# Two-layer cross attention: the normalised context is transposed through DRAM and VectorE instead of TensorE

## The chip, the core and the metric

One NeuronCore of a Trainium2 chip runs the kernel. The metric is the device time of one execution in microseconds (us), from the core's own clock; lower is better. Everything is in float32. TensorE (PE) multiplies, VectorE (DVE), ScalarE (ACT) and GpSimd (POOL) do the rest, and SyncE (SP) issues every DMA.

## What is computed

There are 16 samples of x and a context of 256 rows by 512 columns each. The first layer adds to x a product of projections; the second is a 16-head attention of its result to the layer-normalised context. The part that the change touches is the layer norm of the context, which feeds K and V:

```python
g_x = _conv1x1(g_w, g_b, x_2).transpose(0, 2, 1)          # layer 0, x_2 is the context
theta_x = _conv1x1(theta_w, theta_b, x).transpose(0, 2, 1)
phi_x = _conv1x1(phi_w, phi_b, x_2)
W = einsum('bnc,bcm->bnm', theta_x, phi_x) / 512
y = einsum('bnm,bmc->bnc', W, g_x).transpose(0, 2, 1)
x = batchnorm(_conv1x1(w_w, w_b, y)) + x

a = _layer_norm(audio_kv, ln_gamma, ln_beta)              # layer 1, audio_kv is the context
Q = heads(x @ Wq.T);  K = heads(a @ Wk.T);  V = heads(a @ Wv.T)
attn = softmax(Q @ K.T * 32**-0.5)
x = x + tanh(gate) * (merge(attn @ V) @ Wo.T)
```

## The kernel before

The weights stay in SBUF. The work is staged in **turns**, written as `turn(cb, nb, pb)` on each engine: in one turn sample `cb` is attended and written out, sample `nb` (the next) is projected to Q, K and V and its scores' maxima are found, and sample `pb` (the one after) is loaded, cast, normalised and multiplied by the phi/g weights. The calls are `turn(None, 0, 1)` (the first turn), `turn(0, 1, 2)`, a hardware loop for the samples 1 to 13, `turn(14, 15, None)` and `turn(15, None, None)`. So 14 turns have all three parts; they are the steady turns. The order on each engine is written out by hand, and semaphores (`after(engine, semaphore, sample, count)`) tie the engines together.

Most products are made with high and low parts: an operand is split into a value rounded to fp32r (`..H`, "high") and its remainder (`..L`, "low"), and three of the four part products are summed (`product`, L916).

What matters at the end of a turn, engine by engine:

- TensorE goes through `scores(n)` for the heads 0 to 15 of sample `nb` (L1042). Between them lie V's and the output's matmuls, at n = 11 and 12 the phi/g products of `pb`, at n = 13 `a_transposed` (eight 128x128 transposes of the normalised context into the banks D0 and D1, L925), at n = 14 `theta`. Behind `scores(15)` come output matmuls, then the transposition of the second eight heads' maxima (`maxima_transposed(1)`, L1056), which waits for all 16 maxima, more output matmuls, and in the next turn `scores_t` (L1079), `m_product` (L975, waits for `mL_done` and `pgL_done`) and `k_tile` (waits for `aL_done`).
- Scores go to the PSUM banks D0, D1, ST0, ST1 in turn for n below 10, and then to ST0 and ST1 alternately, since D0 and D1 are given to `a_transposed`. Each bank is free again when its maximum is taken.
- VectorE takes a maximum per head (`maximum(n)`, L809), with `final(0)` (the residual sum of the output, L829), `maxima_rows(0)` (L816, L818) and the two halves of `phi_g_high` (an eviction with bias, L653, and a cast, L659) between them. Behind the last maximum come `a_low` (L678), `maxima_rows(1)`, `theta_low` (L647) and `final(1)`. In the next turn it takes the M product from PSUM (L774).
- ScalarE copies heads into the stacked operands `kst` and `qst` (`k_move`, `q_move`, L541), evicts V (`values`), makes the high parts of context and x (`c_high` L451, `x_high` L446), normalises the context in place in `cin` in two steps of two pieces each (`normalise`, L459 and L464), evicts the transposed context with gamma and beta as a 32-bit tile `a32` and casts it (`a_transposed_out`, L480 and L486), and evicts theta.
- POOL makes the low parts (`c_low` L370, `x_low` L365, `phi_g_low` L384, `out_low` L399), adds halves of the exponentials (L420) and computes rstd (`make_rstd`, L361). In the first turn `cut_low` splits the big weights, the last of them wo (L393, behind `x_low`).
- SP issues, in one queue, the stacks' DMAs (L255, L262), the copies of the maxima's rows (L329), the output (L333), and the loads of context (L242, behind `aT_full`) and x.

`a32` is also used as `o32`, the attended values of sample `cb`, and `pg32` holds the phi/g products in 32 bits.

## Time and profile before

| | |
|---|---|
| median of 3 runs | 771.36 us (771.35 to 771.58) |
| profiled execution | 771.48 us |
| its span on the profile | 769.6 us |
| mean granted TensorE clock | 0.995 of full speed |
| a steady turn (distance of the M products' evictions, 294.31 to 340.16) | 45.85 us |
| instructions in the span | 17826 |

The span runs from the first to the last instruction that the profiler recorded; 1.9 us of the execution lie around it. Times below are us from the span's start. The page gives each engine's busy share, the chain of waits that ended last, and groups of instructions by source line; timelines list one engine's instructions in order with the idle time ahead of each in square brackets and what ended it. A timeline merges neighbouring instructions of one kind (x2, x12). A matmul's end is modelled, so TensorE's pieces are best read from the chain, where each starts when the one before it ends.

### The profile page before, as it was taken

The page shows a single profiled execution, that of the slowest core. Times are in us where ns is not written, and L with a number is a line of the kernel's source. Part 1 is how long each engine was busy: PE and PEld are TensorE (multiplying, and loading weights), DVE is VectorE, ACT ScalarE, POOL GpSimd, SP SyncE. Part 2 cuts the span into 40 slices and gives each one's busy share as a digit, 9 for nine tenths or more (in the row PEclk, how much of TensorE's full clock was granted, in tenths as well). Part 3 has the DMA queues.
Part 4 walks back from the last instruction along what each step waited for, and adds up shares of the span by engine and source line. Part 5 has one row for each costly group of instructions (what it writes and reads, how often), then busy time and mean ns, then how long its engine had stood idle before and what let it go on. Part 6 is the DMA issues. An engine that isn't in the chain of part 4 may idle for free.

```text
span 769.6 us, 17826 instructions
## 1 busy us (share of the span) xinstructions
PE 752.9 (98%) x6024; PEld 642.4 (83%) x6024; DVE 587.5 (76%) x1016; ACT 517.6 (67%) x870; POOL 355.6 (46%) x363
## 2 busy tenths in 40 slices
PE   6988999999999999999999999999999999999998
PEld 6877888888889888888888889888888888889875
DVE  7667777867878687777968778787787968787686
ACT  5576867667585766867667585776758677586733
POOL 4354455445445453455455445553444545445501
PEclk9999999999999999999999999999999999999999
DMA  8341513224141332413224142322513134150221
GB/s 272 93 114 41 127 57 87 54 69 123 56 110 49 94 79 69 123 56 89 49 74 118 56 123 61 85 63 69 123 56 96 43 88 105 63 130 30 58 56 56
DMA packets 33686, 64.73 MB, mean 84 GB/s; under 512 B 7410, under 2 KB 9090, under 8 KB 31618
## 3 DMA queue, kind: packets, MB, share of 16 engines
q1 hardware_dynamic: 33666, 64.46, 30.8%
q8 instruction: 12, 0.20, 0.1%
q14 instruction: 8, 0.07, 0.0%
HBM read 21.90 MB, written 8.40 MB: 39 GB/s over the span
## 4 chain that ended last, share of the span: by engine, by line
PE 91%; DVE 3%; DMA 2%; ACT 1%; SPq 1%; issue 1%; ACTq 0%; DVEq 0%
PE D L916 23%; PE C L916 22%; PE E L916 11%; PE ST L1079 8%; PE PV L1103 8%; PE ST L1042 5%; PE PV L1113 3%; PE D L1042 3%; PE PV L975 2%; PE C L1000 2%; PE D L925 2%; DMA qst<-qst 1%; SPq L255 1%; PE PV L1056 1%; ACT kst L541 1%
## 5 line engine op out<-in xcount | busy, mean ns | idle before, releaser
L420 POOL TENSOR_TENSOR pts<-pt 128x256 f32<-128x256 f32 x240 | 174.9, 742 | 216.8 <-ACT pt L515 142.6
L515 ACT ACTIVATE pt<-ST 128x512 f32<-128x512 f32 x248 | 138.9, 587 | 106.4 <-PE ST L1079 106.4
L753 DVE RECIPROCAL rec<-PV 128x256 f32<-128x256 f32 x62 | 109.0, 1758 | 26.1 <-PE PV L1113 22.2
L809 DVE TENSOR_REDUCE nmx<-ST 128x2 f32<-128x512 f32 x160 | 106.7, 683 | 11.6 <-PE ST L1042 10.4
L916 PE MATMUL C<-wv,cs 128*128 128x512 f32 x384 | 109.3, 396 | 0.0
L916 PE MATMUL D<-cs,wk 128*128 128x256 f32 x768 | 101.1, 281 | 0.0
L916 PE MATMUL D<-xs,wq 128*128 128x256 f32 x768 | 100.7, 281 | 0.0
L916 PE MATMUL E<-wo,os_ 128*128 128x512 f32 x360 | 99.7, 399 | 0.1
L1079 PE MATMUL ST<-qst,kst 99*128 99x256 f32 x496 | 96.5, 292 | 0.0
L916 PEld LDWEIGHTS D<-cs,wk 128*128 128x128 f32 x768 | 95.0, 188 | 0.2
L916 PEld LDWEIGHTS D<-xs,wq 128*128 128x128 f32 x768 | 94.9, 188 | 0.0
L1079 PEld LDWEIGHTS ST<-qst,kst 99*128 99x128 f32 x496 | 75.2, 190 | 16.2 <-ACT pt L515 7.0
L541 ACT ACTIVATE qst<-gp 32x512 fp32r<-32x512 f32 x128 | 80.7, 630 | 4.1
L541 ACT ACTIVATE kst<-ks 32x512 fp32r<-32x512 f32 x128 | 80.4, 628 | 2.7
L809 DVE TENSOR_REDUCE nmx<-D 128x2 f32<-128x512 f32 x96 | 63.2, 688 | 13.0 <-PE D L1042 13.0
L916 PEld LDWEIGHTS E<-wo,os_ 128*128 128x128 f32 x360 | 62.4, 189 | 9.8 <-DVE res L829 0.4
L916 PEld LDWEIGHTS C<-wv,cs 128*128 128x128 f32 x384 | 64.4, 189 | 6.3
L1042 PE MATMUL ST<-kst,qst 97*128 97x256 f32 x320 | 67.0, 293 | 0.2
L1103 PE MATMUL PV<-pt,vt 128*32 128x256 f32 x992 | 66.4, 385 | 0.0
L399 POOL TENSOR_TENSOR os_<-a,os_ 128x512 fp32r<-128x512 f32 x30 | 38.9, 1297 | 57.1 <-DVE os_ L769 57.1
L1042 PEld LDWEIGHTS ST<-kst,qst 97*128 97x128 f32 x320 | 56.0, 191 | 9.8 <-DVE nmx L809 1.1
L736 DVE TENSOR_TENSOR ks<-D,ks 128x512 fp32r<-128x512 f32 x32 | 22.1, 692 | 50.1 <-ACT ks L526 50.1
(123 smaller groups left out, 1219.2 us busy)
## 6 DMA issues: line engine op xcount, KB each, us to landing
cin<-ctx SPq DMA_DIRECT2D x16, 512.0 KB, 3.7
xin<-x SPq DMA_DIRECT2D x16, 512.0 KB, 4.5
kst<-ks SPq DMA_DIRECT2D x128, 64.0 KB
kst<-kst SPq DMA_DIRECT2D x32, 256.0 KB
qst<-gp SPq DMA_DIRECT2D x128, 64.0 KB
qst<-qst SPq DMA_DIRECT2D x32, 256.0 KB
out<-res SPq DMA_DIRECT2D x15, 512.0 KB, 3.0
pt<-wkT SPq DMA_DIRECT2D x1, 1024.0 KB, 8.0
```

The source lines that it names most:

```text
L399: pool.tensor_tensor(os_[:, 1, 2 * i:2 * i + 2, :], o32[:, 2 * i:2 * i + 2, :], os_[:, 0, 2 * i:2 * i + 2, :].bitcast(F32), ALU.subtract). ...
L420: pool.tensor_tensor(pts[:, k % 4, :], pt[:, k % 8, 0:C], pt[:, k % 8, C:2 * C], ALU.add).then_inc(pts_done[0], 1)
L515: act.activation(pt[:, k % 8, :], TB[k % len(TB)][:, :], ACT.Exp, scale=SCALE).then_inc(exp_done[0], 1)
L541: act.activation(dst[0:DH, n:n + 2, :], src[DH * j:DH * j + DH, 0, 2 * half:2 * half + 2, :].bitcast(F32), ACT.Copy).then_inc(moved[half][ ...
L736: dve.tensor_tensor(dst, bank_[:, :].rearrange("p (a t) -> p a t", a=2), hi.bitcast(F32), ALU.subtract).then_inc(done[0], 1)
L753: dve.reciprocal(rec[:, :], src[:, C:2 * C]).then_inc(rec_done[0], 1)
L809: dve.tensor_reduce(nmx[:, :, n], SB[n][:, :].rearrange("p (a s) -> p a s", a=2), AX.X, ALU.max, negate=True).then_inc(max_done[0], 1)
L916: last = pe.matmul(dst, left(a, k), right(b, k), start=(n == 0), stop=(n == len(jobs) - 1))
L1042: last = pe.matmul(SB[n][:, t * C:(t + 1) * C], qst[0:R_MASK + 1, n, t * P:(t + 1) * P], kst[0:R_MASK + 1, n, :], start=True, stop=True)
L1079: last = pe.matmul(TB[k % len(TB)][:, s * C:(s + 1) * C], kst[0:R_ALL, n, s * P:(s + 1) * P], qst[0:R_ALL, n, :], start=True, stop=True)
L1103: pe.matmul(dst[DH * j:DH * j + DH, 0:C], vt[:, s, DH * h:DH * h + DH], pt[:, (g % 2) * 4 + j, s * C:(s + 1) * C], start=(s == 0), stop=(s ...
L1113: last = pe.matmul(dst[DH * j:DH * j + DH, C:2 * C], ones[:, :], pts[:, j, :], start=True, stop=True)
```

## The change

The eight transposes on TensorE stay for the first sample only. For the others:

- ScalarE's `normalise_apart` writes the normalised context to `xhat`, which lies in `pg32`, with the columns reordered: the column (d, r, i), with d = 0 to 3, r = 0 to 3 and i = 0 to 31, goes to the place (r, d, i). It stands right behind the last `q_move` of the turn, ahead of `values`, `c_high` and `x_high`, where `normalise` stood behind all of these. POOL's `make_rstd` moves ahead of `out_low(1)` in the turns that attend.
- SP's `shuffle` stores `xhat` to a DRAM tensor `xb` (512 KB), waits until that has landed, and loads it back with four DMAs of 128 KB into `a32`, one for each quarter r of the partitions, in rows of 128 columns (512 bytes). It stands behind the last `stack_q` and ahead of the four copies of the maxima's rows.
- VectorE's `transposed` does one transpose of 32x32 blocks over 128x1024 elements from `a32` into `cin` (`xhatT`), between `phi_g_high(pb, 0)` and `maximum(13)`. It waits for the four loads and for the context's high and low parts.
- `a_transposed_out` reads that instead of PSUM; `phi_g_out` also waits for the store out of `pg32` to have landed; the load of the next context waits for `a32_done` instead of `aT_full`.
- All 16 scores rotate over the four banks, and each from n = 4 on waits for the maximum of n - 4.

```diff
-        SB = [(DB + ST)[n % 4] if n < 10 else ST[n % 2] for n in range(H)]
+        SB = [(DB + ST)[n % 4] for n in range(H)]
...
+        xhat = pg32[:, :, :].rearrange("p (k a) c -> p k (a c)", k=KC)
+        xhatT = cin[:, :, :].rearrange("p k n -> p (k n)").rearrange("p (d c) -> p d c", d=KN)
+        xb = nc.dram_tensor("xb", (C, N), F32, kind="Internal").ap()
...
-                after_plain(sp, aT_full, s, 0)
+                after_plain(sp, a32_done, s, 0)
                 sp.dma_start(cin[:, :, :], ctx2[s].rearrange("(k p) n -> p k n", p=P)).then_inc(c_in[0], 16)
...
+            def shuffle(s, cb):
+                after_plain(sp, xhat_done, s, 2)
+                after_plain(sp, shuffled, s, -64)
+                sp.dma_start(xb.rearrange("(k p) n -> p k n", p=P), xhat).then_inc(xb_stored[0], 16)
+                after_plain(sp, xb_stored, s, 0)
+                after_plain(sp, aL_done, s, 0)
+                if cb is not None:
+                    after_plain(sp, oL_done, cb, 2)
+                for r in range(4):
+                    sp.dma_start(a32[DH * r:DH * r + DH, :, :].rearrange("j d (b i) -> j (d b i)", i=DH)
+                                 .rearrange("j (b n) -> j b n", n=P),
+                                 xb.rearrange("(b j) (r n) -> r j b n", j=DH, r=4)[r]).then_inc(shuffled[0], 16)
...
                     stack_q(nb, 1)
+                    if pb is not None:
+                        shuffle(pb, cb)
...
+            def normalise_apart(s):
+                after(act, nmean_done, s, 1)
+                after(act, pgL_done, s, 0)
+                for k in range(KC):
+                    act.activation(xhat[:, k, :].rearrange("p (r d i) -> p r d i", r=4, d=KN),
+                                   cin[:, k, :].rearrange("p (d r i) -> p r d i", r=4, d=KN),
+                                   ACT.Identity, bias=nmean[:, k:k + 1]).then_inc(centred[0], 1)
+                after(act, rstd_done, s, 1)
+                for k in range(KC):
+                    after(act, centred, s, k + 1)
+                    act.activation(xhat[:, k, :], xhat[:, k, :], ACT.Identity, scale=rstd[:, k:k + 1]
+                                   ).then_inc(xhat_done[0], 1)
...
                     for j in range(4):
                         q_move(1, j)
+                if pb is not None:
+                    normalise_apart(pb)
...
                     x_high(pb)
-                    normalise(pb)
                     a_transposed_out(pb, cb)
...
+            def transposed(s):
+                after(dve, cH_done, s, 1)
+                after(dve, cL_done, s, 1)
+                after(dve, shuffled, s, 0)
+                dve.transpose(xhatT, a32[:, :, :].rearrange("p d (b i) -> p (d b i)", i=DH)
+                              .rearrange("p (b d i) -> p d b i", d=KN, i=DH)).then_inc(xT_done[0], 1)
...
                 if pb is not None:
                     phi_g_high(pb, 0)
+                    transposed(pb)
                 if projects:
                     maximum(13)
...
-                        after(pe, max_done, nb, n - 3 if n < 12 else n - 1)
+                        after(pe, max_done, nb, n - 3)
...
-                    if pb is not None and n == 13:
-                        a_transposed(pb, nb)
```

Two places show how the order moves. The first is VectorE at the end of `turn(0, 1, 2)`, before the change; L653 and L659 are the eviction and the cast of phi/g, L809 a maximum, L816 and L818 the rows of maxima, L678 `a_low`.

```order
L829 SCALAR_TENSOR_TENSOR res<-E,gate_t,res 128x512 [waits res_done,O_full]
L809 TENSOR_REDUCE nmx<-ST 128x2 [waits pre_full]
L816 CAST mrow<-PV 8x256 [waits mrow_in,mT_full]
L818 TENSOR_TENSOR mrow<-PV,mrow 8x256 [waits mH_done]
L809 TENSOR_REDUCE nmx<-ST 128x2 [waits pre_full] x2
L653 TENSOR_TENSOR pg<-C,bias_pg 128x512 [waits pg_full,pgL_done]
L659 CAST gp<-pg 128x4x128 [waits pg32_done]
L809 TENSOR_REDUCE nmx<-ST 128x2 [waits pre_full]
L653 TENSOR_TENSOR pg<-C,bias_pg 128x512 [waits pg_full,pgL_done]
L659 CAST gp<-pg 128x4x128 [waits pg32_done]
L809 TENSOR_REDUCE nmx<-ST 128x2 [waits pre_full] x2
L678 TENSOR_TENSOR cs<-a,cs 128x512 [waits aH_done] x2
```

The same place after the change, from the first phi/g eviction on (L707, L713; the maxima are L863, `a_low` is L732):

```order
L707 TENSOR_TENSOR pg<-C,bias_pg 128x512 [waits pg_full,xb_stored,pgL_done]
L713 CAST gp<-pg 128x4x128 [waits pg32_done]
L700 STREAM_TRANSPOSE cin<-a 128x1024 [waits shuffled,cL_done,cH_done]
L863 TENSOR_REDUCE nmx<-D 128x2 [waits pre_full]
L707 TENSOR_TENSOR pg<-C,bias_pg 128x512 [waits pg_full,xb_stored,pgL_done]
L713 CAST gp<-pg 128x4x128 [waits pg32_done]
L863 TENSOR_REDUCE nmx<-ST 128x2 [waits pre_full] x2
L732 TENSOR_TENSOR cs<-a,cs 128x512 [waits aH_done] x2
```

One instruction is new, and the last three maxima, the second phi/g pair and `a_low` stand behind it. The second place is SP's queue at the end of the same turn, after the change; L260 and L267 are the stacks' DMAs, L287 and L293 the store and the four loads of `shuffle`, L350 the copies of the maxima's rows.

```order
L260 DMA qst<-gp 32x512 [waits QL_done]
L260 DMA qst<-gp 32x512 x3
L267 DMA qst<-qst 32x2048 [waits q_moved1]
L287 DMA xb<-pg 128x2x512 [waits shuffled,xhat_done]
L293 DMA a<-xb 32x8x128 [waits oL_done,aL_done,xb_stored]
L293 DMA a<-xb 32x8x128 x3
L350 DMA qst<-mrow 1x8x256 [waits mH_done]
L350 DMA qst<-mrow 1x8x256 [waits mL_done]
```

Before, the rows of L350 (then L329) followed those of L267 (then L262) directly; now five DMAs and a wait for one of them stand between.

## Rows read from the trace of the kernel before

**Rows 1.** The page, busy time of each engine over the span

```profile
PE 752.9 (98%) x6024; PEld 642.4 (83%) x6024; DVE 587.5 (76%) x1016; ACT 517.6 (67%) x870; POOL 355.6 (46%) x363
```

**Rows 2.** Chain that ended last, steady turn: start us, us, what

```profile
332.92 0.88 PE D L925 x8
...
335.66 1.41 PE E L916 x6
337.07 0.22 PE PV L1056 x2
337.29 1.40 PE E L916 x6
...
339.16 0.96 PE PV L975 x8
```

**Rows 3.** Timeline of DVE, same turn: start us, us, engine, what [idle before]

```profile
328.93 0.75 DVE L829 SCALAR_TENSOR_TENSOR res<-E,gate_t,res 128x512 f32<-128x512 f32 x1
...
332.16 0.67 DVE L653 TENSOR_TENSOR pg<-C,bias_pg 128x512 f32<-128x512 f32 x1
332.86 0.43 DVE L659 CAST gp<-pg 128x512 fp32r<-128x512 f32 x1
...
333.81 0.68 DVE L653 TENSOR_TENSOR pg<-C,bias_pg 128x512 f32<-128x512 f32 x1
...
335.70 0.69 DVE L809 TENSOR_REDUCE nmx<-ST 128x2 f32<-128x512 f32 x1 [0.15 <-PE ST L1042]
336.31 1.28 DVE L678 TENSOR_TENSOR cs<-a,cs 128x512 fp32r<-128x512 f32 x2
...
337.95 0.41 DVE L818 TENSOR_TENSOR mrow<-PV,mrow 8x256 fp32r<-8x256 f32 x1
```

**Rows 4.** Timeline of ACT, same turn

```profile
320.24 2.60 ACT L541 ACTIVATE qst<-gp 32x512 fp32r<-32x512 f32 x4
...
329.06 1.34 ACT L459 ACTIVATE cin<-cin,nmean 128x512 f32<-128x512 f32 x2 [1.14 <-issue]
330.30 1.32 ACT L464 ACTIVATE cin<-cin,rstd 128x512 f32<-128x512 f32 x2
```

**Rows 5.** Timeline of SP's queue, same turn

```profile
323.44 0.54 SPq L262 DMA_DIRECT2D qst<-qst  x1
```

**Rows 6.** The page, DMA issues: KB each, us from issue to landing

```profile
cin<-ctx SPq DMA_DIRECT2D x16, 512.0 KB, 3.7
...
out<-res SPq DMA_DIRECT2D x15, 512.0 KB, 3.0
...
out<-res SPq DMA_DIRECT2D x2, 256.0 KB, 2.0
```

**Rows 7.** Line L255: duration of one DMA issue, ns min/median/max

```profile
L255 SPq DMA_DIRECT2D kst<-ks x128: 518/586/593, 31.9 to 731.7; - x128
```

**Rows 8.** Groups by form: busy us, mean ns of one, idle before

```profile
L659 DVE CAST gp<-pg 128x512 fp32r<-128x512 f32 x32 | 15.4, 480 | 1.0
...
L829 DVE SCALAR_TENSOR_TENSOR res<-E,gate_t,res 128x512 f32<-128x512 f32 x30 | 22.2, 740 | 0.0
...
L689 DVE TENSOR_TENSOR cs<-cin,cs 128x1024 fp32r<-128x1024 f32 x1 | 1.2, 1220 | 0.0
```

**Rows 9.** Timeline of POOL, same steady turn

```profile
326.56 2.41 POOL L370 TENSOR_TENSOR cs<-cin,cs 128x1024 fp32r<-128x1024 f32 x1 [2.88 <-ACT cs L451]
...
333.37 1.29 POOL L384 TENSOR_TENSOR gp<-pg,gp 128x512 fp32r<-128x512 f32 x1 [2.04 <-DVE gp L659]
```

**Rows 10.** Timelines of ACT, POOL, DVE, PE: first turn and start-up

```profile
43.52 2.59 ACT L541 ACTIVATE qst<-gp 32x512 fp32r<-32x512 f32 x4
...
53.32 4.59 POOL L393 TENSOR_TENSOR wo<-pt,wo 128x2048 fp32r<-128x2048 f32 x1
...
56.64 1.54 DVE L659 CAST gp<-pg 128x512 fp32r<-128x512 f32 x1
...
61.10 0.38 PE L1056 MATMUL PV<-ident,nmx 128*8 128x128 f32 x2 [1.39 <-DVE nmx L809]
...
19.42 0.44 PE L964 MATMUL E<-ident,x 128*128 128x128 f32 x2 [3.43 <-DVE x L716]
```

**Rows 11.** Windows: busy us of each engine, then PEclk, DMA

```profile
22.00:23.00 1.00, 1.00 (x5) 0.80 (x4) 0.80 (x2) 0.56 (x1) 0.00 (x0) 0.50 1.06 412
```

More of the change, by code:

```diff
@@ L179, in two_layer_cross_attention @@
         bias_stored = sem("bias_stored", 0)
+        xb_stored, shuffled, xT_done = sem("xb_stored", 16), sem("shuffled", 64), sem("xT_done", 1)
         HALF_IN = (2 * 5 + 1) * 16
@@ L423, in turn @@
                             out_low(0)
+                    if pb is not None:
+                        make_rstd(pb)
                     out_low(1)
                 if pb is not None:
-                    make_rstd(pb)
+                    if cb is None:
+                        make_rstd(pb)
                     c_low(pb)
@@ L465, in normalise @@
                                    ).then_inc(xhat_done[0], 1)
+            def normalise_apart(s):
[4 more added lines that the diff above has]
+                                   cin[:, k, :].rearrange("p (d r i) -> p r d i", r=4, d=KN),
+                                   ACT.Identity, bias=nmean[:, k:k + 1]
+                                   ).then_inc(centred[0], 1)
+                after(act, rstd_done, s, 1)
[3 more added lines that the diff above has]
+                                   ).then_inc(xhat_done[0], 1)
             def theta_high(s):
@@ L477, in a_transposed_out @@
                 for d in range(KN):
-                    if d % 2 == 0:
+                    if is_first(s):
                         after(act, aT_full, s, d // 2 + 1)
-                    act.activation(a32[:, d, :], DB[d // 2][:, (d % 2) * C:(d % 2) * C + C], ACT.Identity,
+                        normal = DB[d // 2][:, (d % 2) * C:(d % 2) * C + C]
+                    else:
+                        after(act, xT_done, s, 0)
+                        normal = xhatT[:, d, :]
+                    act.activation(a32[:, d, :], normal, ACT.Identity,
                                    bias=vec[:, V_LB + d:V_LB + d + 1],
@@ L595, in turn @@
                         q_move(1, j)
+                if pb is not None:
+                    normalise_apart(pb)
                 if pb is not None and cb is None:
@@ L649, in theta_low @@
                                          op1=ALU.subtract).then_inc(thL_done[0], 1)
+            def transposed(s):
[4 more added lines that the diff above has]
+                              .rearrange("p (b d i) -> p d b i", d=KN, i=DH)).then_inc(xT_done[0], 1)
             def phi_g_out(s, i):
+                if not is_first(s):
+                    after(dve, xb_stored, s, 0)
                 after(dve, pg_full, s, i + 1)
@@ L917, in product, with a_transposed @@
                 return last
-            def a_transposed(s_, nb):
+            def a_transposed(s_):
                 after(pe, xhat_done, s_, 2)
                 for d in range(KN):
-                    if d % 2 == 0 and nb is not None:
-                        after(pe, max_done, nb, 9 + d // 2)
                     for s in range(KC):
@@ L957, in _ @@
             phi_g(0, 1, None)
-            a_transposed(0, None)
+            a_transposed(0)
             keep_warm(10)
```

## Prediction, made before the changed kernel ran

> **What bounds the kernel now.** I read the busy shares first: TensorE is busy 98% of the span, VectorE 76% [rows 1]. So TensorE is the bound on average, and taking 8 transposes from it looks like a gain. Shares are means, so next the chain of waits in a steady turn (45.84 us; 14 turns both attend a sample and normalise the next but one). There TensorE's pieces stand end to end: transposes 332.92 (0.88 us), output product 335.66, maxima transposed 337.07, output product 337.29, M product 339.16 [rows 2]. Last, VectorE's timeline of the same stretch [rows 3]: from `final(0)` at 328.93 its eleven rows follow without an idle note until 335.55; then it idles 0.15 us, and the last maximum ends at 336.39 (335.70 + 0.69). That maximum is what the transposition of the maxima waits for. It stood ready 0.68 us before TensorE asked at 337.07. So VectorE, loose over the turn, is nearly tight just here, and the change adds its work in this stretch.
>
> **TensorE's part.** Eight transposes go: 0.88 us a turn [rows 2], so TensorE would reach the maxima at 336.19. The M product comes 2.09 us after that point (337.07 to 339.16), and nothing behind it has slack that could take up a delay. The four banks throughout take away a wait of `scores` on the maximum just before; in steady turns TensorE's pieces are end to end with the waits, and VectorE, not the bank, orders the maxima: worth 0. What they do give is that scores 13 to 15 don't wait behind the new block transpose.
>
> **VectorE's part.** One block transpose of 128x1024 f32 per sample, ahead of `maximum(13)`, with five operations queued behind it before the last maximum (two maxima more, the second phi/g eviction and its cast among them). No row of before shows the operation. Bounds: below, twice the 0.35 us that the SBUF cast of 512 columns takes from start to start at its fast rate (332.86 to the next operation at 333.21, a mean busy of 0.48) [rows 3, 8], 0.70 us; above, twice the 0.74 us of the slowest 512-column elementwise operation, 1.48 us [rows 8]. I take the only 128x1024 row of VectorE, 1.22 us busy, less the 0.07 us by which back-to-back operations overlap here: 1.15 us [rows 8]. Last maximum then: 336.39 - 0.15 + 1.15 = 337.39; TensorE starts 0.06 us later, at 337.45. Against 337.07 that is **+0.38 us a turn**, not -0.88: TensorE waits 1.26 us where it waited 0. Over 14 turns +5.3 us; with the two bounds -1.0 (-0.07 a turn) and +9.9 (+0.71).
> The Trainium skill (Vector Engine (DVE) Microarchitecture Reference, the section on the reshape front-end) says that the transpose mode sustains one element per cycle and lane; by it 1024 elements are some 1.07 us, an estimate, which speaks for the row taken and against the cast's doubled rate; by it the sum would be 1 us less.
> The path of the values behind it: ScalarE's six operations of `a_transposed_out` follow the transpose, and VectorE meets `a_low` after the last maximum as before (336.31 in before); ScalarE needs 1.7 us to the first half, VectorE has 2.95 us of work meanwhile. Not on the path. The last row of maxima (`mL`, 338.36 in before [rows 3]) comes at 339.36, just ahead of M at 339.54.
>
> **The round trip: is it in time?** ScalarE's `normalise_apart` now stands right behind the last `q_move`, ending 322.84; its four pieces take 2.56 us (329.06 to 331.62 in before), so xhat is ready at 325.4 [rows 4]. SP has issued its stacks by 323.98 [rows 5]. The store of 512 KB lands 3.0 us after issue like the output's [rows 6]: 328.4. Then four reads of 128 KB; each issue takes 0.59 us like a stack's [rows 7], so the last begins at 330.15. It lands 2.0 us later (256 KB) at best, 3.7 us (512 KB) at worst [rows 6]: 332.15 to 333.85. VectorE is free for the transpose at 333.29 (332.86 + 0.43 [rows 3]). I take it as in time, since its size is nearest the small DMA: 0 us, up to 0.56 us a turn at the other end. On SP the four mrow copies are queued behind this; the first is ready at 330.6 and leaves at 332.5, needed by the next maxima rows at about 338: covered by 5 us. The next context load (now behind `a32_done`) leaves 1 us later behind the output, needed some 17 us on: covered. On POOL rstd moves ahead of `out_low(1)`, into an idle stretch: 0. `c_high` slips by some 0.4 us behind the normalisation, and `c_low`, which ended at 328.97 [rows 9], ends at 329.4, where phi/g wants it at 329.3: 0.1 us on TensorE, which VectorE's chain hides.
>
> **The first turn** is different [rows 10]. ScalarE's q_moves end at 46.11; the 2.6 us of normalisation now stand ahead of the context's and x's casts, so POOL's cut of wo moves from 53.32 to about 55.9 and ends at 60.5. VectorE's cast of the first phi/g half, 0.43 us elsewhere, took 1.54 us and ended 0.27 us behind that cut: POOL held it. So it ends at 60.75, 2.6 us later; with the transpose's 1.15 us, +3.7 us. TensorE already waited 1.39 us for VectorE there, so all of it counts. Its idle time grows to 6.0 us (0.88 + 1.39 + 3.7). At start-up 3.43 us of idle before 19.42 were followed by three windows at granted clock 0.50 (1.2 GHz), the middle one shown [rows 11]: 3 us at half speed cost 1.5 us. I add **5.2 us**.
>
> **Sum.** 771.5 (the profiled execution; median of the runs 771.36) + 5.3 + 3.7 + 1.5 = **782 us**, 1.4% slower.
>
> **Rivals.**
> *B, the round trip is late.* For: 512-byte rows, which no DMA of the loop moves, a DRAM write whose end must be awaited, then quarter reads into 32 partitions each. Against: the arithmetic above leaves 1.1 us at the good end. Each us behind 333.29 is 14 us in all: at the bound of 0.56 us it is 790, with the larger DMA's 1.7 us on top a second time 814; I take 1.0 us, **796**. It decides from the point at which the last quarter lands behind 333.29.
> *C, the block transpose needs what POOL holds.* The 1.54 us cast shows that a fast SBUF-to-SBUF operation of VectorE stands still while POOL works. POOL's `phi_g_low(0)` starts at 333.37 and takes 1.29 us [rows 9], and the transpose wants to start at 333.29. If it is of that kind and comes second, it starts at 334.66: +1.37 us a turn, with 0.70 us for itself, so 1.30 a turn and 18 us: **795**. If it comes first it is cheap instead: 775. The Trainium skill (SBUF — State Buffer, the section on its two separate sides) says that the pair of ports shared with GpSimd is an exclusive lock, held for the whole instruction, by whichever starts first, a VectorE operation in a two-port mode among them; the 1.54 us row agrees.
> *D, TensorE stays the bound and keeps the gain*: **759 us** (771.5 - 14 x 0.88, with no loss in the first turn). For: 98% busy, 76% for VectorE. It needs the last maximum by 336.13, which means that the transpose costs VectorE nothing in the stretch: it would have to lie in an idle piece, as it does if the operations ahead of it run earlier than the rows say, the four banks letting scores and maxima bunch. Each 0.1 us off the 1.15 is 1.4 us: under 0.77 us a steady turn gains, under 0.40 us the whole does, since the first turn's 5.2 us are 0.37 us of each of the 14. Against: no idle note before 335.55.
> That the transposes don't leave TensorE is excluded: only the first sample keeps them.
>
> **How the numbers follow.** 0.2% of 771 us, 1.5 us, is about what can be told from no change. Forecast A 0.57 (own range 776 to 787: transpose's cost, the clock part absent or twice), B 0.17, C's late form 0.06, its cheap form 0.03, D and its part-way forms 0.17, of which 0.05 end at about zero. Faster 0.12, within 0.2% 0.05, slower 0.83. The range takes A, C and B's lower two thirds, and the cheap end: 771 to 799.
>
> **What would show it.** Right: per steady turn about 46.2 us; on the chain at the transposed maxima, TensorE idle 1.2 us behind VectorE's maximum; a block transpose of 1.1 to 1.3 us with no idle time before it; in the first turn a cast of phi/g near 4 us, and windows at 0.50 behind it. Wrong: a VectorE idle time ahead of the transpose that ends with a DMA (B), a transpose of some 2 us that ends 0.7 us behind POOL (C), or a turn of 45.0 us with no idle time on TensorE (D). A transpose under 0.40 us start to start would turn the sign by itself.

## The result and the profile after

The changed kernel takes **785.76 us** (median; 785.05 to 786.47) against 771.47 (771.35 to 772.52) for the kernel before on the same chip: ratio 1.0182 [1.0165, 1.02], slower by 14.3 us. The prediction said 782, with a range from 771 to 799.

The profiled execution took 786.06 us, with a span of 784.3 against 769.6 before. A turn is measured here from VectorE's first operation on M (now L828) to the same operation of the next turn:

| stretch | before | after | difference | forecast |
|---|---|---|---|---|
| start to the first M | 64.17 | 67.96 | +3.79 | +3.7, and the clock |
| second turn | 46.00 | 48.85 | +2.85 | +0.38 |
| the other 13 turns | 596.76 | 605.18 | +8.42 (0.65 each) | +4.9 |
| last M to the end | 62.67 | 62.31 | -0.36 | 0 |
| span | 769.6 | 784.3 | +14.7 | +10.5 |

The page's busy times over the span, and its two rows of DMA issues for the new transfers (KB each, us to landing):

```profile
PE 747.7 (95%) x5904; PEld 632.0 (81%) x5904; DVE 605.3 (77%) x1031; ACT 518.6 (66%) x870; POOL 354.2 (45%) x363
...
xb<-pg SPq DMA_DIRECT2D x15, 512.0 KB, 2.8
a<-xb SPq DMA_DIRECT2D x60, 128.0 KB, 2.9
```

The 120 transposes have left TensorE and its share fell from 98% to 95% [rows 1]. An engine that does less and ends later is waiting. The waits by line name for whom (us in total, times, longest):

```profile
PE PV L1109 <- DVE nmx L863: 22.0, 16, 5.8
```

**A steady turn.** The chain of waits from the last maxima on (start us, us, what):

```profile
345.32 1.29 DVE nmx L863 x2
346.61 0.04 issue
346.66 0.38 PE PV L1109 x2
...
348.91 1.15 PE PV L1028 x8
350.06 1.41 PE D L971 x12
```

Before, the chain at this place was TensorE alone; now VectorE's last two maxima stand ahead of L1109, the transposition of the maxima. Two pieces of TensorE itself have also become longer: that transposition from 0.22 to 0.38 us, the M product (L1028) from 0.96 to 1.15 [rows 2]. VectorE's timeline of the same turn says what it did until then:

```profile
338.25 0.75 DVE L883 SCALAR_TENSOR_TENSOR res<-E,gate_t,res 128x512 f32<-128x512 f32 x1
...
342.19 0.43 DVE L713 CAST gp<-pg 128x512 fp32r<-128x512 f32 x1
342.53 1.24 DVE L700 STREAM_TRANSPOSE cin<-a 128x1024 f32<-128x1024 f32 x1
343.69 0.66 DVE L863 TENSOR_REDUCE nmx<-D 128x2 f32<-128x512 f32 x1
...
345.32 1.28 DVE L863 TENSOR_REDUCE nmx<-ST 128x2 f32<-128x512 f32 x2
346.52 1.50 DVE L732 TENSOR_TENSOR cs<-a,cs 128x512 fp32r<-128x512 f32 x2
...
348.37 0.41 DVE L872 TENSOR_TENSOR mrow<-PV,mrow 8x256 fp32r<-8x256 f32 x1
```

The transpose runs right behind the cast, with no idle note: neither the loads nor POOL held it. It costs 1.16 us from start to start (342.53 to 343.69). From `final(0)` to L1109 it is now 8.41 us (338.25 to 346.66), and was 8.14 (328.93 to 337.07) [rows 2, 3]: +0.27. With +0.16 and +0.19 of the two longer pieces that is 0.62, and a turn has gone from 45.85 to 46.46 to 46.51. So the 0.65 us a turn of the table are accounted for but 0.03.

Where the 0.16 and the 0.19 come from, the weight loads say. Those of the kernel before at the two places:

```profile
336.68 0.32 PEld L1056 LDWEIGHTS PV<-ident,nmx 128*8 128x8 f32 x2
...
338.88 1.03 PEld L975 LDWEIGHTS PV<-gp 128*128 128x128 f32 x8
```

After:

```profile
346.66 0.09 PEld L1109 LDWEIGHTS PV<-ident,nmx 128*8 128x8 f32 x2 [1.45 <-DVE nmx L863]
...
348.84 1.01 PEld L1028 LDWEIGHTS PV<-gp 128*128 128x128 f32 x8
```

Before, the first load stood 0.39 us ahead of its product (336.68, 337.07) and the second 0.28 us (338.88, 339.16). Now the first is what waits for the last maximum, and the second starts 0.06 us behind the end of the rows of maxima (348.37 + 0.41 = 348.78), which it needs.

The rows end 2.18 us behind the end of the last maximum (346.60); before it was 1.97 (338.36 against 336.39) [rows 3]. Between them stands `a_low`, two operations in the group L732, which take 1.50 us where they took 1.28, and both halves have grown. GpSimd's second `phi_g_low` ends at 346.76, so it is still at work when the first half starts at 346.52; before, it ended at 336.32, and `a_low` started at 336.31. The first half takes 0.78 us for 0.68. The second half then waits for ScalarE. GpSimd, and ScalarE's timeline:

```profile
345.49 1.27 POOL L405 TENSOR_TENSOR gp<-pg,gp 128x512 fp32r<-128x512 f32 x1 [1.49 <-DVE gp L713]
```

```profile
343.89 1.10 ACT L523 ACTIVATE a<-cin,vec 128x256 f32<-128x256 f32 x2 [6.28 <-DVE cin L700]
...
346.66 0.63 ACT L529 ACTIVATE cs<-a 128x512 fp32r<-128x512 f32 x1
```

ScalarE starts `a_transposed_out` 5.64 us behind `final(0)`, where it was 4.55 (333.48), since it now waits for the whole transpose and not for the first half of eight small ones; the first of its two pairs takes 1.10 us out of SBUF where it took 1.02 out of PSUM. Its last cast ends at 347.29, and the second half of `a_low` starts at 347.32, 0.80 us behind the first where it was 0.60.

**The round trip** is in time in a steady turn. SP's queue:

```profile
334.87 0.37 SPq L287 DMA_DIRECT2D xb<-pg  x1
337.78 1.81 SPq L293 DMA_DIRECT2D a<-xb  x4
```

Each load takes 0.45 us to issue; the last one leaves at 339.14 and lands at 342.13, 0.40 us ahead of the transpose.

**The first turn.** Timelines of VectorE, POOL and TensorE, then windows (busy us of PE, PEld, DVE, ACT, POOL; PEclk; DMA):

```profile
56.28 3.92 DVE L713 CAST gp<-pg 128x512 fp32r<-128x512 f32 x1
60.13 1.23 DVE L700 STREAM_TRANSPOSE cin<-a 128x1024 f32<-128x1024 f32 x1
...
55.35 4.57 POOL L414 TENSOR_TENSOR wo<-pt,wo 128x2048 fp32r<-128x2048 f32 x1
...
64.25 0.59 PE L1109 MATMUL PV<-ident,nmx 128*8 128x128 f32 x2 [5.78 <-DVE nmx L863]
...
67.72 2.76 PE L971 MATMUL D<-cs,wk 128*128 128x256 f32 x12
```

```profile
60.00:61.00 1.00, 0.00 (x0) 0.00 (x0) 1.00 (x2) 0.00 (x0) 0.72 (x1) 0.71 0.00 0
61.00:62.00 1.00, 0.00 (x0) 0.00 (x0) 1.00 (x3) 0.55 (x2) 0.55 (x1) 0.50 0.00 0
...
70.00:71.00 1.00, 1.00 (x8) 1.00 (x7) 0.00 (x0) 0.11 (x1) 0.00 (x0) 0.67 0.06 16
```

The cast waits for POOL's cut of wo (55.35 + 4.57 = 59.92) and takes 3.92 us for 0.43. TensorE starts L1109 at 64.25, not 61.10 [rows 10]: +3.15 us. The granted clock is at 0.50 (1.2 GHz) by 61, in the gap itself, and back at 1.00 only behind 71. That adds 0.64 us up to the first M (3.71 us from L1109 to it, 3.07 before), and the product of twelve matmuls behind it takes 2.76 us, where the same timeline has 1.69 us in the variant warm below, whose clock doesn't fall.

**The second turn** has one more loss. SP's queue, and VectorE:

```profile
100.38 0.38 SPq L287 DMA_DIRECT2D xb<-pg  x1
104.75 1.81 SPq L293 DMA_DIRECT2D a<-xb  x4
```

```profile
109.24 1.25 DVE L700 STREAM_TRANSPOSE cin<-a 128x1024 f32<-128x1024 f32 x1 [1.00 <-DMA a<-xb]
```

The store took 4.35 us here, not 2.8, and VectorE idled 1.00 us for the loads. It is the only one of the 15 transposes with an idle note. The trace's DMA packets point to what held the store: at 101.36, inside it, a packet of 16 KB starts on the queue that the page lists as q8, instruction, and takes 1.25 us. Fifteen of the 16 small packets that end the store, one to each DMA engine, are through by 102.83; the last comes at 104.28, behind a row of 2 KB packets one after another, as of one engine that was late. The turn is 2.38 us longer than in warm (46.47), which has neither this nor the low clock: 1.00 us for the loads leaves 1.38 us for the clock, 2.02 with the 0.64.

### The profile page after: what moved, and what is told of

It is laid out like the page before. It is cut to its first block, busy times and chain, and to the rows that moved or that the text cites. A ratio compares the mean times of both kernels' runs of the same rounds, so it can differ in the third digit from the quotient of the medians.

```text
span 784.3 us, 17770 instructions
## 1 busy us (share of the span) xinstructions
PE 747.7 (95%) x5904; PEld 632.0 (81%) x5904; DVE 605.3 (77%) x1031; ACT 518.6 (66%) x870; POOL 354.2 (45%) x363
## 4 chain that ended last, share of the span: by engine, by line
PE 78%; DVE 13%; issue 5%; DMA 2%; ACT 1%; SPq 1%; DVEq 0%; ACTq 0%
PE D L971 23%; PE C L971 15%; PE E L971 8%; PE ST L1132 8%; PE PV L1156 8%; DVE nmx L863 7%; PE PV L1166 3%; PE D L1095 3%; PE ST L1095 3%; DVE pg L707 2%; PE PV L1028 2%; PE C L1053 2%; PE PV L1109 1%; DVE mrow L870 1%; DVE x L770 1%
## 5 line engine op out<-in xcount | busy, mean ns | idle before, releaser
L523 ACT ACTIVATE a<-cin,vec 128x256 f32<-128x256 f32 x60 | 32.6, 590 | 98.4 <-DVE cin L700 98.4
L863 DVE TENSOR_REDUCE nmx<-D 128x2 f32<-128x512 f32 x128 | 84.3, 682 | 13.6 <-PE D L1095 13.6
L863 DVE TENSOR_REDUCE nmx<-ST 128x2 f32<-128x512 f32 x128 | 84.8, 684 | 8.3 <-PE ST L1095 8.3
L391 POOL TENSOR_TENSOR cs<-cin,cs 128x1024 fp32r<-128x1024 f32 x15 | 36.1, 2409 | 63.1 <-ACT cs L475 63.1
```

What stands on the lines that cost most here:

```text
L391: pool.tensor_tensor(cs[:, 1, :], cin[:, :, :].rearrange("p k n -> p (k n)"), cs[:, 0, :].bitcast(F32), ALU.subtract).then_inc(cL_done[0], 1)
L523: act.activation(a32[:, d, :], normal, ACT.Identity, bias=vec[:, V_LB + d:V_LB + d + 1], scale=vec[:, V_LG + d:V_LG + d + 1]).then_inc(a32 ...
L863: dve.tensor_reduce(nmx[:, :, n], SB[n][:, :].rearrange("p (a s) -> p a s", a=2), AX.X, ALU.max, negate=True).then_inc(max_done[0], 1)
```

## The experiments

Unless something else is said, each kernel below is the changed one with the edit shown. Each group of variants was timed beside the kernel before on one chip, where that took 772.02 us (dummy, no_transpose, quarter, old_banks), 771.70 (rows_first, early_cut, casts_on_act, best) and 771.79 (warm, before_early, best2). Steady turns are taken as above.

### VectorE's new work alone: dummy

The kernel before, its transposes on TensorE, with a VectorE operation of about the block transpose's length at the same place:

```diff
                     phi_g_high(pb, 0)
+                    if cb is not None:
+                        dve.tensor_reduce(scratch[:, :], wk[:, 0, 0:2, :].rearrange("p k n -> p (k n)").bitcast(F32),
+                                          AX.X, ALU.max)
                 if projects:
                     maximum(13)
```

> The kernel before, with one VectorE reduction over 1024 f32 columns (its result unused) where the changed kernel has the block transpose, in the 14 steady turns; TensorE keeps its transposes, no round trip. Theory V (VectorE's stretch before the last maximum sets the end): the last maximum is 1.15 us less 0.15 us later, 0.38 us behind TensorE's time, and TensorE restarts cold, as in the changed kernel (2.25 us to the M product instead of 2.09): +0.54 us a turn, +7.6 us, 779 us; with the first weight load of the M product exposed as well 781. Rival R (the round trip through DRAM and its traffic make the loss): VectorE has slack, 771.5 us.

Measured: 778.35 us (777.61 to 780.23), ratio 1.0083 [1.0067, 1.01]; a steady turn is 46.37 us. The chain:

```profile
337.35 1.21 DVE scratch L882
...
341.47 0.38 PE PV L1060 x2
...
343.72 1.06 PE PV L979 x8
```

With all eight transposes still on TensorE, the turn is 0.52 us longer: what TensorE is relieved of in the changed kernel is only time that it spends waiting. Both pieces of TensorE behind the wait are longer here too (0.38 for 0.22, 1.06 for 0.96), though ScalarE's `a_transposed_out` is as before. The M product again waits for the rows of maxima: its first weight load starts at 343.56, the rows end at 343.50, and the first half of `a_low` ahead of them takes 0.80 us for 0.68 beside GpSimd's `phi_g_low`, which ends at 341.58:

```profile
341.33 1.40 DVE L679 TENSOR_TENSOR cs<-a,cs 128x512 fp32r<-128x512 f32 x2
```

So 0.10 of the 0.19 us comes with VectorE being late and meeting GpSimd, without any change on ScalarE; ScalarE's share in the changed kernel is the other 0.09.

### TensorE's relief alone: no_transpose

The kernel before without the transposes behind the first sample; ScalarE reads the normalised context untransposed (this part of the computation is left out, and VectorE has nothing new):

```diff
-                    if pb is not None and n == 13:
-                        a_transposed(pb, nb)
...
+                    else:
+                        after(act, xhat_done, s, 2)
+                        normal = cin[:, d // 2, (d % 2) * C:(d % 2) * C + C]
```

> The kernel before without its eight transposes on TensorE for samples 1 to 15; ScalarE reads the normalised context untransposed from SBUF instead (so K and V are of the wrong operand), no round trip, no work for VectorE. Theory V: TensorE is 0.88 us earlier at the maxima, VectorE's last maximum at 336.24 holds it 0.11 us: -0.77 us a turn, 760.7 us. Were TensorE alone the bound: -0.88 us a turn, 759.2 us. Rival R': VectorE or another engine already sets the turn's length, and nothing is gained: 771 us.

Measured: 764.67 us (763.27 to 766.56), ratio 0.9917 [0.9897, 0.9938]; a turn is 45.25, 0.60 us shorter, where 0.77 was expected. The chain:

```profile
333.44 0.02 issue
333.46 0.38 PE PV L1060 x2
...
335.71 1.07 PE PV L979 x8
```

So the whole prize is some 7 us of 771. Even with VectorE doing nothing new, its last maximum comes 0.02 us too late, and this miss of 0.02 us makes the transposition take 0.38 us, since its weight load is no longer ahead of it. The M product takes 1.07 us for the reason seen in dummy: its first weight load (335.56) follows the rows of maxima (335.51), and the first half of `a_low` takes 0.80 us beside GpSimd. Of the 0.88 us that TensorE was relieved of, 0.28 us went there.

### A quarter of the transpose: quarter

The block transpose covers 256 of its 1024 columns; three quarters of the operand stay untransposed, so this part of the computation is left out too.

```diff
-dve.transpose(xhatT, a32[:, :, :].rearrange("p d (b i) -> p (d b i)", i=DH)
-                              .rearrange("p (b d i) -> p d b i", d=KN, i=DH)).then_inc(xT_done[0], 1)
+dve.transpose(xhatT[:, 0:1, :], a32[:, :, :].rearrange("p d (b i) -> p (d b i)", i=DH)
+                              .rearrange("p (b d i) -> p d b i", d=KN, i=DH)[:, 0:1]).then_inc(xT_done[0], 1)
```

> The changed kernel with the block transpose over 256 of its 1024 columns only (three quarters of the operand stay untransposed), store and loads through DRAM as they are. Theory V: the operation costs 0.33 us instead of 1.16, the last maximum is 0.83 us earlier, TensorE waits 0.3 us for it instead of 1.2; with the restart costs mostly gone a steady turn is 45.6 us instead of 46.5: 772 to 774 us. Rival R: the round trip is what costs, so about 785 us as in the changed kernel.

Measured: 773.48 us (771.47 to 775.79), ratio 1.0021 [1.0008, 1.0033]; a turn is 45.67. VectorE's timeline:

```profile
335.22 0.44 DVE L700 STREAM_TRANSPOSE cin<-a 128x256 f32<-128x256 f32 x1
```

It takes 0.80 us less of VectorE, and the turn is 0.80 us shorter (46.47 to 45.67); store, loads and waits for them are all still there. So a steady turn pays for the transpose's length one for one, and nothing for the round trip. The M product still takes 1.15 us here, 0.09 more than in dummy: `a_transposed_out` out of SBUF remains, and with it the wait of `a_low`'s second half.

### The banks back: old_banks

```diff
-        SB = [(DB + ST)[n % 4] for n in range(H)]
+        SB = [(DB + ST)[n % 4] if n < 10 else ST[n % 2] for n in range(H)]
...
-after(pe, max_done, nb, n - 3)
+after(pe, max_done, nb, n - 3 if n < 12 else n - 1)
```

> The changed kernel with the scores of the last six heads back on two banks in alternation. Theory V: scores(15) now waits for maximum(13), which ends at 344.35 where TensorE wants to issue at 343.86; that 0.5 us lies before a wait for the last maximum that is longer, so nothing: 785.5 us (785 to 786.5). Rival: the bank rotation pays in the changed kernel, and without it each turn is 0.5 us longer: 792 us.

Measured: 785.16 us (784.74 to 786.03), ratio 1.0176 [1.0159, 1.0193], a turn of 46.47: the four banks are worth nothing. TensorE's timeline shows why. The wait that they took away moves part of the same idle time to another place:

```profile
343.33 0.50 PE L1095 MATMUL ST<-kst,qst 97*128 97x256 f32 x2 [0.41 <-DVE nmx L863]
...
345.58 0.38 PE L1109 MATMUL PV<-ident,nmx 128*8 128x128 f32 x2 [0.35 <-DVE nmx L863]
```

### The rows of maxima first: rows_first

If the M product's weight load waits for rows that stand behind a late half of `a_low`, then putting the rows ahead of that half gives the 0.19 us back.

```diff
                 if pb is not None:
-                    a_low(pb)
+                    a_low(pb, [0])
                 if projects and attends:
                     maxima_rows(1)
+                if pb is not None:
+                    a_low(pb, [1])
```

> The changed kernel with the second half's rows of maxima taken between the two halves of a_low instead of behind both. Theory V': of the 0.63 us that a steady turn lost, 0.27 is the later last maximum, 0.16 the cold restart of TensorE there, and 0.19 the M product's exposed first weight load, half of that because the rows come late (a_low's second half waits for ScalarE). With the rows early the M product takes 1.06 us as in the two kernels where they are in time, not 1.15: -0.09 us a turn, 784.3 us. Rival: the late second half of a_low itself holds TensorE's k_tile, and then this edit changes nothing or costs: 785.5 us or more.

Measured: 782.49 us (781.84 to 783.85), ratio 1.014 [1.0122, 1.0159]; a turn is 46.29, 0.19 us shorter, twice what was expected. The chain:

```profile
346.15 0.38 PE PV L1111 x2
...
348.42 0.96 PE PV L1030 x8
```

The M product is back at 0.96 us; the transposition of the maxima keeps its 0.38. So the late rows cost the whole 0.19 us in the changed kernel, and the wait itself the 0.16. Here the rows end 1.47 us behind the last maximum (347.56 against 346.09), and the M product's first weight load, at 348.15, has no need to wait for them. The first half of `a_low` still takes its 0.78 us beside GpSimd; it only costs nothing any more.

### The first turn: early_cut and warm

early_cut makes the fourth cut of wo (ScalarE's and POOL's parts) right behind the third, ahead of the context's cast:

```diff
                         cut_high(2)
+                        cut_high(3)
...
                     cut_low(2)
+                    cut_low(3)
```

> The changed kernel with ScalarE's and POOL's cut of wo moved to the start of the first turn, so that POOL doesn't hold VectorE's cast of phi/g at its end. Theory: the cast takes 0.43 us instead of 3.92, TensorE's idle time of 5.8 us falls to about 2.3 us, too short a gap here for the granted clock to fall, so the eleven windows at 0.50 to 0.71 go as well. First turn -3.5 us, the time at half speed -2 to -3 us: 779 to 780.5 us. Rival: the clock falls anyway: 782.3 us; POOL's earlier cut delays something else in the first turn: over 783 us.

Measured: 782.02 us (780.38 to 783.47), ratio 1.013 [1.0108, 1.0151]. The first M comes at 64.58 us, not 67.96, so the delay by POOL's cut is as told. But the second turn is 49.23: the clock still fell, as the rival had it, though for less long. TensorE stood idle for 2.29 us, began again at 61.07, and the granted clock fell within the window from 61 to 62 (windows, columns as above):

```profile
60.00:64.00 4.00, 2.57 (x13) 2.29 (x14) 3.49 (x7) 3.20 (x7) 2.34 (x2) 0.69 0.02 4
64.00:68.00 4.00, 4.00 (x32) 4.00 (x32) 2.16 (x7) 1.09 (x2) 1.68 (x4) 0.88 0.41 131
```

warm leaves the delay as it is, and fills TensorE's gap with 45 transposes of the identity whose result nobody reads:

```diff
+                if not attends:
+                    for _ in range(45):
+                        pe.transpose(EB[:, 0:P], ident[:, :], ident[:, :])
                 if projects:
                     maxima_transposed(1)
```

> The changed kernel with 45 transposes of the identity into bank E ahead of the second transposition of the maxima in the first turn only, so that TensorE has some 5 us of work in the 5.8 us in which it waits there. Theory: the fall of the granted clock to 0.50 between 61 and 71 us cost 2.5 us (two products at 2.04 and 2.76 us instead of about 1.2 and 1.5); it goes away and nothing else changes: 783 us. Rival: the clock costs nothing, since VectorE's chain sets that stretch as well: 785.5 us.

Measured: 783.25 us (782.83 to 784.42), ratio 1.0147 [1.0123, 1.017]. The granted clock stays at 1.00 from 56 to 72 us. The first M is at 67.92 as in the changed kernel, since the cast with its wait for POOL starts 0.71 us later here, which eats the gain up to that point. From L1109 to it are 3.07 us again, as in the kernel before. The second turn is 46.47 us and not 48.85: no slow product, and no late loads (the store left at 98.85, the loads at 101.78; no 16 KB packet falls into it). Of the 3.2 us between the two profiled executions 2.4 lie there; most of the rest is in the third turn, which is 46.51 and not 47.37.

### The casts on ScalarE: casts_on_act

To shorten the stretch ahead of the last maximum, the two casts of phi/g move from VectorE to ScalarE, the second between the halves of `a_transposed_out`:

```diff
+            def phi_g_cast_act(s, i):
+                after(act, pgL_done, s, 0)
+                after(act, pg32_done, s, i + 1)
+                act.activation(gpv[:, 2 * i:2 * i + 2, :, 0, :],
+                               pg32[:, 2 * i:2 * i + 2, :].rearrange("p m (w c) -> p m w c", w=2),
+                               ACT.Copy).then_inc(pgH_done[0], 1)
```

> The changed kernel with the two casts of phi/g (0.35 us each in VectorE's stretch) on ScalarE, which stands idle there for 6.3 us. The last maximum comes 0.70 us earlier. Theory V alone would give 0.70 us a turn, and 2.5 us in the first turn since ScalarE's cast isn't held by POOL: 773 us. But ScalarE's second cast lies between the two halves of a_transposed_out, which makes a_low's second half and with it the rows of maxima later: the M product can't start before 349.07 (348.91 now), so a steady turn keeps 46.5 us and only the first turn gains: 781 to 783 us. That is what I expect.

Measured: 786.24 us (783.19 to 788.85), ratio 1.0179 [1.0151, 1.0206]; turns of 46.6 to 46.8. It gains nothing, against what was expected. VectorE's timeline:

```profile
345.17 1.35 DVE L744 TENSOR_TENSOR cs<-a,cs 128x512 fp32r<-128x512 f32 x1
346.82 0.69 DVE L744 TENSOR_TENSOR cs<-a,cs 128x512 fp32r<-128x512 f32 x1 [0.30 <-ACT cs L538]
```

The maxima end sooner, but `a_low` and the rows behind it do not. Its first half takes 1.35 us for 0.68, since VectorE comes to it while GpSimd's `phi_g_low` has still to work until 345.98. Its second waits for the last cast of `a_transposed_out`, which now has the cast of phi/g in its middle. Now ScalarE's chain holds the M product: on the timeline it starts 3.2 us behind the transposition of the maxima, where it started 2.2 us behind.

### Together: best, best2, and the early cut on the kernel before

best is rows_first, casts_on_act and early_cut in one:

> The last three edits together: rows of maxima ahead of a_low's second half, casts of phi/g on ScalarE, wo cut early. Then the M product hangs on VectorE's maxima alone: a steady turn is 46.48 - 0.70 - 0.09 = 45.7 us, and the first turn loses only the transpose. 14 x 0.15 less than before in the steady turns, nothing or 1 us in the first: 768 to 771 us. If VectorE's stretch weren't what sets the turn, casting elsewhere would leave 46.4 us and 777 us or more.

Measured: 771.66 us (769.99 to 773.74), ratio 0.9998 [0.9986, 1.0009], a turn of 45.85: what the kernel before takes and just above the 768 to 771 expected, though casts_on_act alone gained nothing. VectorE's timeline shows two new limits: the transpose has come so early that it starts only when the fourth load has landed (332.31 + 3.13 = 335.44), and `a_low` stands still beside POOL's subtraction of phi/g, 338.68 to 339.96:

```profile
335.46 1.25 DVE L708 STREAM_TRANSPOSE cin<-a 128x1024 f32<-128x1024 f32 x1
...
339.16 1.35 DVE L742 TENSOR_TENSOR cs<-a,cs 128x512 fp32r<-128x512 f32 x1
```

before_early is the kernel before with early_cut's edit:

> The kernel before with ScalarE's and POOL's cut of wo at the start of the first turn, as in the changed kernel's version. VectorE's cast took 1.54 us there because POOL held it; now 0.43: -1.1 us of TensorE's 1.39 us wait in the first turn, nothing else: 770.5 us, a difference near what can be told. Rival: the early cut delays the second context load or the first products: over 772 us.

Measured: 771.69 us (769.85 to 772.64), ratio 0.9988 [0.9975, 1.0001]: no difference that the measurement tells. In its profiled execution the cast does take 0.43 us and TensorE waits 0.79 us for 1.39, but the granted clock is at 0.50 from 53 to 58 us, and the first M comes at 65.96.

best2 goes further than best: the transpose stands behind `maximum(13)`, ScalarE also makes the high part of the first rows of maxima, the second rows of maxima stand ahead of both halves of `a_low`, and `theta_low` moves into the next turn.

```diff
-                    transposed(pb)
                 if projects:
                     maximum(13)
+                if pb is not None:
+                    transposed(pb)
...
+            def rows_high(s):
+                after(act, mT_full, s, 1)
...
+                    if cb is not None:
+                        theta_low(nb)
```

> The changed kernel with VectorE's stretch made shorter than TensorE's: both casts of phi/g and the high part of the first rows of maxima on ScalarE; the block transpose behind maximum(13), where the loads have landed; the second rows of maxima ahead of a_low; theta_low moved into the next turn; wo cut early. The last maximum is then 0.1 us ahead of or behind TensorE's arrival, so a steady turn is 45.0 to 45.3 us (45.85 before, 46.48 changed): 14 turns gain 8 to 12 us on before, and the first two turns keep some 2.5 us of loss (late round trip, clock): 763 to 767 us. If the turn is set by something else than VectorE's stretch, such as the round trip, it stays at 45.8 us as in the version before it: 771 us or more.

Measured: 775.17 us (773.28 to 776.78), ratio 1.004 [1.0029, 1.0052]; a turn of 46.02. This was a clear miss. The last maximum is early, and yet the turn is long. The chain behind it:

```profile
341.66 0.63 DVE res L905
...
342.96 0.80 DVE ms L852
...
343.79 0.30 DVE ms L854
...
344.13 0.62 PE E L990 x3
```

TensorE now waits for M's cuts instead: `a_low` is held by ScalarE's last cast (ends 341.02), `final`, M and its casts queue behind it, and the cast that takes 0.24 us in the changed kernel takes 0.80 beside two POOL operations (342.23 to 343.67). VectorE's work of a turn was moved along the turn, not taken out, and two places of TensorE ask for it some 5 us apart.

## Why the prediction came out as it did, step by step

**Right: what limits the turn.** The last maximum, not TensorE's own work, sets when L1109 starts. The transpose's duration was taken as 1.15 us from start to start and measured 1.16. The Trainium skill (Vector Engine (DVE) Microarchitecture Reference, the section on the reshape front-end) has one element per cycle and lane, an estimate of 1.07 us; the trace agrees, with 0.09 us on top. quarter shows that the turn pays for it one for one. The step to L1109 was forecast at +0.38 us and came out at +0.27: the stretch behind the transpose, with the last two maxima back to back, is 0.12 us shorter than before.

**Mis-sized: the steady turn, +5.3 us for 14 turns.** It measured 0.65 us a turn, not 0.38, although the step to L1109 was smaller than forecast. The sum took each TensorE piece behind the wait at its old length, and three things were left out.

- The transposition after a wait takes 0.16 us more, its weight load no longer ahead of it, which no_transpose shows even for a wait of 0.02 us.
- VectorE's stretch behind the last maximum was moved by 1.00 us with its length kept: 1.97 us to the end of the rows, hence "just ahead of M". It became 2.18 us. About 0.1 of that is GpSimd. `a_low` had started at the very moment when `phi_g_low` ended, and now it starts 0.23 us too early. In this kernel, and in all nine variants where it starts before that end, its first half ends 0.55 us behind GpSimd (346.76 and 347.30 here); dummy has this part alone and loses 0.10 us by it.
- The step "Not on the path" on ScalarE **failed**. It compared the first half of `a_transposed_out` with VectorE's work and stopped there. In the trace of before, ScalarE's last cast ends at 336.73 and the second half of `a_low` starts at about 336.91: a cover of 0.18 us, which the prediction did not look at. By its own numbers ScalarE would start 1.03 us later and VectorE come to `a_low` 1.00 us later, which the cover would have borne. Measured, ScalarE starts 1.09 us later and its work is 0.15 us longer, while VectorE comes only 0.89 us later: 0.35 us against 0.18. With that the second half of `a_low` starts 0.80 us behind the first, and 0.72 in dummy; the M product loses the other 0.09 us.

rows_first shows that the late rows are worth 0.19 us; dummy shows how the sum divides.

**Right in sum: the first turn, +5.2 us.** The parts moved against each other: TensorE's delay was 3.15 us and not 3.7 (POOL's cut began at 55.35, not 55.9), the clock's share 2.02 and not 1.5, together 5.17. The mechanism of the cast held by POOL stands: early_cut takes 3.4 us off the time to the first M. The Trainium skill (SBUF — State Buffer, the section on its two separate sides) calls the port pair that VectorE shares with GpSimd an exclusive lock for the whole instruction; the 3.92 us for 0.43 agree, the cast ending 0.28 us behind POOL's.

**Right in 14 of 15 turns: the round trip at 0 us.** Landing to transpose leaves 0.40 us in the steady turn. Rival B, that it is late, came true once, in the second turn, for 1.00 us, and for a reason that it did not name: the 16 KB packet of the instruction queue. The variants bear this out. Where such a packet starts within the store of the second turn, 0.97 or 0.98 us behind its start, the store takes 4.1 to 4.35 us (after, quarter, old_banks, rows_first, early_cut, best2); where it starts 0.03 us behind, 3.8 (best); where it starts 0.72 us ahead of the store, 3.0 (casts_on_act); and in warm, with the last one 6.4 us ahead, 2.9. No variant moves the packet alone.

**Right: the banks (0), and no rival C.** The 15 block transposes take 1231 to 1246 ns. In the steady turn POOL's operation starts 0.17 us behind the transpose, and is not seen to be held either.

**Rival D** had too high a prize and the wrong place. Taking the transposes away is worth 0.60 us a turn and not 0.88, as no_transpose shows; quarter, which adds 0.36 us to VectorE, keeps 0.18 us of it (45.67 against 45.85), and since a turn pays one for one, the point of no gain lies at some 0.54 us. The prediction had it at 0.77 us for a steady turn, without the two longer pieces of TensorE. (Its count of five operations between the transpose and the last maximum is one too many; no term rests on it.)

Together: 10.5 us forecast for the profiled execution, 14.7 measured. Of the 4.2 us, 3.6 are the steady turns, 1.0 the late store, -0.4 the end of the kernel, where nothing was forecast.

## What to carry to other kernels

Before moving work off the engine at 98%, look at how much slack the next engine has at the one place where the first waits for it: here 0.68 us, so that 1.16 us of new work there cost more than 0.88 us of relief gave. When an operation is delayed, follow each of its users to the last half and the last cast, and compare delays (1.24 against 0.89 us here), not only the first half with the work ahead of it. A bound engine that starts to wait pays more than the wait: the weight load there no longer runs ahead. And an operation that comes to stand at another time can meet a third engine's work that it had just missed, as `a_low` met GpSimd's: look at what the others do at the new place.

## What the runs showed of the hardware

- A missed start on TensorE has a price of its own. With a wait of 0.02 us (no_transpose) as with one of over a us (after), the small transposition takes 0.38 us for 0.22. The M product, whose weight load waits for rows that end 0.05 to 0.06 us ahead of it, takes 1.06 to 1.15 for 0.96; with the rows early it takes 0.96 although the transposition waited (rows_first).
- The granted clock fell to 0.50 while TensorE stood still, about 2 us after its last matmul ended (58.46), and was below 1.00 until some 6 us into the work behind the gap. 45 transposes in the gap, whose result nobody reads, kept it at 1.00. In early_cut it fell too, behind a gap of 2.29 us.
- Besides the SBUF-to-SBUF cast, VectorE's subtraction of two operands is held by POOL: 1.35 us for 0.68 while POOL works from 338.68 to 339.96 (best), and a cast of 128x128 takes 0.79 for 0.24 (best2). The subtraction ends 0.55 us behind POOL's operation whether it starts 0.23 us (after) or 0.8 us (best) ahead of that one's end. The same page of the Trainium skill (SBUF — State Buffer, the section on its two separate sides) names an operation with two SBUF inputs among those that the lock blocks, against a GpSimd operation that reads SBUF; the 1.35 us row agrees.
- A pair of ScalarE's activations over 128x256 took 1.10 us out of SBUF and 1.02 out of PSUM. The Trainium skill (VectorE: DVE Perf Modes, the section on the trn2 errata) gives ScalarE a fixed part of 224 cycles from SBUF and 172 from PSUM at 1.2 GHz; the 52 cycles between them are 0.04 us an activation, an estimate. The trace agrees, with 0.04 us each.
- A store landed late where a packet of the instruction queue fell into it: one of 16 KB took 1.25 us inside the second turn's store of 512 KB, which landed after 4.35 us for 2.8, and five variants show the same.
